# Dummy matmuls re-timed, one normalisation moved to VectorE, one row sum moved forward, a last product in column halves

## The diff under test

Dummies are added at five places (two of them behind waits for the first tile's arrival and its variance), one is taken from `WARM_GATHER` and one added to `WARM_SUM`. Tile 1 is normalised by VectorE, as tile 0 was, instead of ScalarE. `dot_x1` of tile 6 is issued within the last step's turn of the loop. The product with `w2` runs all of its first 128 columns and then all of its second, into two banks, each followed by its own `slot_rows` instruction.

```diff
-WARM_GATHER = 15
+WARM_GATHER = 14
+WARM_LANDED = 3
+WARM_MOMENTS = 2
 WARM_BIAS = 4
+WARM_POWER = 3
+WARM_NATURAL = 2
-WARM_SUM = 2
+WARM_SUM = 3
+WARM_SHIFT = 1
...
-        ffn_ps = natural_ps[:, 0:D]
+        ffn_ps = [bank[:, P:2 * P] for bank in (natural_ps, row_ps)]
...  # TensorE
+            pe.wait_ge(d_x[0], 16)
+            keep_warm(WARM_LANDED, row_ps)
+            pe.wait_ge(s_veps, 1)
+            keep_warm(WARM_MOMENTS, row_ps)
             transpose_xn(0)
...
             keep_warm(WARM_BIAS, row_ps)
-            for t in range(4, NT):
-                facts_to_natural(t)
+            facts_to_natural(4)
+            facts_to_natural(5)
+            keep_warm(WARM_POWER, row_ps)
+            facts_to_natural(6)
+            facts_to_natural(7)
+            keep_warm(WARM_NATURAL, row_ps)
             pe.wait_ge(s_natural, 1)
...
             pe.matmul(sum_ps, same_batch[:, :], expo[:, :], start=True, stop=True).then_inc(s_sum, 1)
+            keep_warm(WARM_SHIFT, natural_ps)
...
-            for f in range(NF):
-                pe.wait_ge(s_g, f + 1)
-                mm = pe.matmul(ffn_ps, gT[:, f, :], w2_in[:, f, :], start=(f == 0), stop=(f == NF - 1))
-            mm.then_inc(s_ffn, 1)
+            for c in range(NK):
+                for f in range(NF):
+                    pe.wait_ge(s_g, f + 1)
+                    mm = pe.matmul(ffn_ps[c], gT[:, f, :], w2_in[:, f, P * c:P * c + P], start=(f == 0), stop=(f == NF - 1))
+                mm.then_inc(s_ffn, 1)
...  # ScalarE
             keep_xT(0)
-            normalise_x(1)
...  # VectorE
-            def normalise_first():
+            def normalise_first(t):
...
-            scale_mean(1)
+            normalise_first(1)
...
                 mean_x1(k - 4)
+                if k == NI - 1:
+                    dot_x1(k - 4)
                 route(k - 6)
...
             shift_var_last()
-            dot_x1(NT - 2)
             dot_x1(NT - 1)
...
-            dve.wait_ge(s_ffn, 1)
-            dve.scalar_tensor_tensor(out=slot_rows[:, :], in0=ffn_ps, scalar=weight[:, 0:1], in1=bias_slots[:, :],
-                                     op0=ALU.mult, op1=ALU.add).then_inc(s_rows, 1)
+            for c in range(NK):
+                half = slice(P * c, P * c + P)
+                dve.wait_ge(s_ffn, c + 1)
+                dve.scalar_tensor_tensor(out=slot_rows[:, half], in0=ffn_ps[c], scalar=weight[:, 0:1],
+                                         in1=bias_slots[:, half], op0=ALU.mult, op1=ALU.add).then_inc(s_rows, 1)
```

More of the change, by code:

```diff
@@ L339, in transpose_xn @@
             def transpose_xn(t):
-                if t == 0:
-                    pe.wait_ge(s_xn0, 1)
+                if t < 2:
+                    pe.wait_ge(s_xn0, t + 1)
                 else:
-                    pe.wait_ge(s_xn, t)
+                    pe.wait_ge(s_xn, t - 1)
                 for k in range(NK):
@@ L496, in normalise_x @@
             def normalise_x(t):
-                act.wait_ge(s_mmean, t)
+                act.wait_ge(s_mmean, t - 1)
                 act.activation(xn[:, t, :], x1[:, D * t:D * t + D], ACT.Identity, bias=minus_mean[:, t:t + 1],
@@ L642, in _ @@
                                     bass.IndirectOffsetOnAxis(row_index[:, 0:1], 0)).then_inc(d_base, 16)
-            pool.wait_ge(s_rows, 1)
+            pool.wait_ge(s_rows, NK)
             pool.indirect_dma_start(out_rows, bass.IndirectOffsetOnAxis(row_index[:, 0:1], 0),
@@ L766, in stats_x @@
                 dve.tensor_scalar(var_eps[:, t:t + 1], mean_var[:, t, 1:2], EPS, None, ALU.add).then_inc(s_veps, 1)
-            def normalise_first():
[L769 to L772, removed]
+            def normalise_first(t):
+                dve.wait_ge(s_mean, t + 1)
+                dve.wait_ge(s_rstd, t + 1)
+                dve.tensor_scalar(xn[:, t, :], x1[:, D * t:D * t + D], mean_var[:, t, 0:1], rstd[:, t:t + 1],
+                                  ALU.subtract, ALU.mult).then_inc(s_xn0, 1)
             def scale_mean(t):
@@ L791, in accumulate @@
                     dve.wait_ge(s_acc, k)
-                    dve.wait_ge(s_xn, min(k, NT - 1))
+                    dve.wait_ge(s_xn0, 2)
+                    if k > 1:
+                        dve.wait_ge(s_xn, min(k, NT - 1) - 1)
                 dve.wait_ge(s_y, k + 1)
@@ L884, in _ @@
             finish_masks()
-            normalise_first()
+            normalise_first(0)
             stats_x(1)
```

## What the kernel has to compute

```python
# layer 1, E = 4 experts, W = ctx_2048 (its four 256 x 256 matrices)
xn = layernorm(x)
e  = minimum(clip(token_ids, 0, 12499) // 3125, 3)
g  = silu(xn @ W[e].T); u = xn @ W[e].T
x  = x + (g * u) @ W[e].T
# layer 2
z = layernorm(x)
logits = z @ Wr + br
weights, idx = top_k(logits, 32)          # in each batch of 256
tokens = sort(idx)
out = gelu(z[tokens] @ W1 + b1) @ W2 + b2 # 32 x 256 -> 1024 -> 256
x = x + z.at[tokens].add(softmax(weights) * out)
```

## Baseline

| | before |
|---|---|
| time, median of 3 (range) | 65.76 us (65.51 to 67.45) |
| profiled execution: its time / span of the trace | 65.49 / 63.7 us |
| TensorE matmul / weight load | 53.0 us (83%) / 39.0 us (61%) |
| VectorE / ScalarE / GpSimd | 38.4 / 27.7 / 34.7 us |
| `keep_warm` into `row_ps` (L337) | 25 matmuls, 550 ns mean |
| chain that ended last: VectorE / TensorE / GpSimd / DMA | 23% / 18% / 11% / 11% |

### Profiler output for the unedited kernel

The page is one execution under the profiler, slowest core; times in us unless marked ns, Lnnn a source line. Parts: engine busy times, 40 slices in busy tenths (PEclk is TensorE's granted clock), DMA queues, the critical chain, the costliest instruction groups (busy, mean ns, idle before and its releaser), DMA issues.

```text
span 63.7 us, 1237 instructions
## 1 busy us (share of the span) xinstructions
PE 53.0 (83%) x311; PEld 39.0 (61%) x313; DVE 38.4 (60%) x202; ACT 27.7 (43%) x72; POOL 34.7 (54%) x74
## 2 busy tenths in 40 slices
PE   2998999577999999999899884699997789999200
PEld 0225333357889888987899753599343569988000
DVE  3476718786788999966999979439938240000300
ACT  5600000284756476945786799940003612830000
POOL 5980887888866136893888988887006000000140
PEclk9999999999999999999999999756999999999999
DMA  0384047379576333889982202132200200000020
GB/s 0 83 284 133 0 103 239 89 250 303 182 231 211 138 124 122 206 334 355 361 297 102 85 15 82 57 108 82 82 0 0 82 0 0 0 0 0 0 72 10
DMA packets 5766, 7.68 MB, mean 121 GB/s; under 512 B 824, under 2 KB 4928, under 8 KB 5760
## 3 DMA queue, kind: packets, MB, share of 16 engines
q1 hardware_dynamic: 4896, 5.25, 25.4%
q0 software_dynamic: 864, 2.36, 11.3%
HBM read 6.43 MB, written 1.18 MB: 120 GB/s over the span
## 4 chain that ended last, share of the span: by engine, by line
issue 29%; DVE 23%; PE 18%; POOL 11%; DMA 11%; POOLq 2%; DVEq 1%
DMA x<-in_x,source 11%; PE h_ps L337 4%; DVE x L794 4%; POOL rstd L588 4%; POOL threshold L626 3%; DVE stats L762 3%; PE row_ps L337 3%; DVE gu L783 2%; DVE product L825 2%; PE row_ps L430 2%; POOLq L53 2%; PE y_ps L363 2%; POOL base_slots L641 2%; DVE mean_var L764 2%; PE xT_ps L430 1%
## 5 line engine op out<-in xcount | busy, mean ns | idle before, releaser
L354 PE MATMUL h_ps<-xT,w_it 128*128 (+1 forms) x88 | 12.5, 285 | 1.3 <-ACT xT L503 1.3
L354 PEld LDWEIGHTS h_ps<-xT,w_it 128*128 128x128 f32 x88 | 10.7, 191 | 3.2 <-issue 3.2
L363 PE MATMUL y_ps<-w_it,gu 128*128 128x256 f32 x44 | 11.5, 384 | 0.5 <-DVE gu L783 0.5
L337 PE MATMUL row_ps<-warm 128*128 128x512 bf16 x25 | 9.7, 550 | 1.3 <-DVE warm L656 1.2
L583 POOL DMA_INDIRECT x<-in_x,source x8 | 8.0, 1002 | 3.3 <-DVE source L706 1.8
L600 POOL DMA_INDIRECT out<-base,source x8 | 8.1, 1016 | 1.9 <-issue 1.3
L363 PEld LDWEIGHTS y_ps<-w_it,gu 128*128 128x128 f32 x44 | 7.5, 190 | 1.4 <-DVE gu L783 0.8
L503 ACT ACTIVATE xT<-xT_ps 128x256 f32<-128x256 f32 x8 | 3.0, 379 | 9.3 <-PE xT_ps L345 9.2
L644 POOL DMA_INDIRECT out<-slot_rows,row_index x1 | 1.0, 982 | 11.1 <-DVE slot_rows L984 11.1
L588 POOL TENSOR_TENSOR rstd<-var_eps,minus_half 128x1 f32<-128x1 f32 x8 | 4.5, 561 | 4.2 <-DVE var_eps L766 4.2
L337 PEld LDWEIGHTS row_ps<-warm 128*128 128x128 bf16 x26 | 3.0, 128 | 5.4 <-issue 3.6
(11 more groups left out here) (160 smaller groups left out, 96.5 us busy)
## 6 DMA issues: line engine op xcount, KB each, us to landing
w_it<-in_wT SPq DMA_DIRECT2D x11, 256.0 KB, 3.0
w_in<-in_w SPq DMA_DIRECT2D x2, 1024.0 KB, 8.2
wr_all<-in_wr SPq DMA_DIRECT2D x1, 128.0 KB, 3.2
b_all<-in_b SPq DMA_DIRECT2D x1, 128.0 KB
x<-in_x,source POOLq DMA_INDIRECT x8, 3.2
out<-base,source POOLq DMA_INDIRECT x8
tok<-in_tokens SPq DMA_DIRECT2D x1, 4.0 KB, 1.6
br_all<-in_br SPq DMA_DIRECT2D x1, 0.5 KB, 2.9
```

The source lines that it names most:

```text
L337: pe.matmul(bank[:, :], warm[:, 0:P], warm[:, :], start=True, stop=True)
L354: mm = pe.matmul(h_ps[k % 2][:, f, :], w_it[:, k, c, P * f:P * f + P], xT[:, c, bass.ds(first_column, P)], start=(c == 0), stop=(c == NK - 1))
L363: mm = pe.matmul(y_ps[k % 2], gu[:, k % 2, c, :], w_it[:, k, c, :], start=(c == 0), stop=(c == NK - 1))
```

## Expected

TensorE was taken to hold the kernel through the eleven steps, then a serial tail. The sum +0.3 - 0.65 - 0.6 - 0.45 - 0.15, with 0.15 back, gave -1.4 us from about 65.6: 64.25 us, range 63.5 to 65.3.

## Timing with the edit

Faster: a run takes 1.7% less time than it did.

The changed kernel takes 64.5 us (median of 5, 64.41 to 64.67); the kernel before takes 65.76 us (65.51 to 69.11 on the same chip). The ratio is 0.983, with an interval of 0.980 to 0.986. The profiled executions took 65.49 and 64.41 us, with spans of 63.7 and 62.2 us.

A forecast was written before the change was run, and what follows sets the result against it.

The forecast's parts named there:

- The mechanism of the tail: Behind the eleven steps, logits to selected rows' product: dummies after facts 5 and 7 should hold TensorE's clock at full.
- The head's loss: Ahead of the first transpose: four net added dummies start it some 0.5 us later, part absorbed; 0.3 us lost.
- the row sum moved forward: In the tail, where VectorE waits for TensorE: moving the row sum there saves its 0.45 us.
- tile 1's normalisation on VectorE: At the head: buys nothing, since TensorE gets to tile 1's transpose only after tile 0's first product.
- the head's dummies: Ahead of the first transpose: four more, net, about 0.2 us each, counted only as a loss.
- The first count: At the logits: follows its row products after about 0.7 us, not 1.37 us; 0.65 us gained in the sum.
- TensorE behind VectorE at the selections: TensorE's last selection starts at 47.32 us, VectorE's last choice ends at 46.57; about 0.6 us of this goes.
- The halves: Last product keeps 0.11 us per 128-column pass; the last eviction, split likewise, ends about 0.15 us earlier.
- The base rows' wait: Behind the selections: the base rows' gather may then wait for the last scatter, giving 0.15 us back.

## Looking back

### Why the prediction was right, and where its terms were not

The forecast was 64.25 us with a range of 63.5 to 65.3, and 52% for a gain of over 2%; 64.5 us were measured, 1.7% less than before by the ratio. The mechanism of the tail was right. The head's loss had the right size and the wrong reason, and a loss outside of the span was not in the sum at all.

Luck has a part in the number. The forecast took the one trace before, in which the clock falls, for the rule. All five executions of the kernel before that the ratio rests on took 65.51 us or more. In 4 of 14 others, on two more chips, the clock held and the time was 64.10 to 64.45 us; against those there is no gain.

**Main cause.** TensorE's clock no longer falls ahead of the logits. Before, TensorE stood still for 1.10 us between the facts, and the granted clock of the windows from 41 to 44 us was 0.50 (the 1.2 GHz level). The last facts of the kernel before, the chosen rows' index, and two of those windows (PEclk is third from the end):

```profile
40.05 0.75 PE L368 MATMUL natural_ps<-facts_back,back_row 128*128 128x24 f32 x4 [1.10 <-DVE facts_back L843]
...
47.68 0.16 DVE L955 CAST row_index<-row_ps 128x1 uint32<-128x1 f32 x1 [1.11 <-PE row_ps L441]
...
41.00:42.00 1.00, 0.93 (x4) 0.93 (x5) 0.02 (x1) 1.00 (x1) 0.89 (x1) 0.50 0.37 131
...
43.00:44.00 1.00, 1.00 (x6) 1.00 (x6) 0.90 (x5) 0.00 (x0) 0.69 (x2) 0.50 0.30 106
```

With five dummies around that hole the granted clock is 1.00 (2.4 GHz) and the chosen rows' index comes at 46.33 us for 47.68, although the steps before it run 0.35 us late. With these five dummies alone added to the kernel before, the index came at 46.51 us. With them alone taken out of the changed kernel, where the row sum moved forward leaves a hole of 0.60 us, the clock fell in the traced execution, of 66.02 us, with the index at 47.92; another took 66.07 us, and three, at mean granted clocks of 0.985 and more, took 64.43 to 64.52.

What the falls cost shows in the kernel before, over 14 executions on two chips:

| mean granted clock | executions | time |
|---|---|---|
| 0.984 to 1.00 | 4 | 64.10 to 64.45 us |
| 0.956 to 0.973 | 5 | 65.34 to 65.92 us |
| 0.938 | 1 | 66.78 us |
| 0.888 to 0.891 | 4 | 69.03 to 69.19 us |

The changed kernel had 0.987 to 1.00 in all five, and 64.41 to 64.67 us; with only the last product made whole again it had 0.986 to 1.00 in all four. It is no faster than the kernel before at its best; what it brings is that the clock held in all nine of these executions, where it held in 4 of 14 before. These are small counts. Only profiled executions have a trace, so that the executions at 0.89 lost their clock at the head is argued and not shown.

**The head: size right, reason wrong.** The forecast had the steps held by TensorE, four more dummies that cost 0.3 us, and tile 1's normalisation on VectorE that buys nothing. The ninth step's second product came 0.34 us late. But with the head's dummies put back as before, and all else of the change kept, it was still late by 0.35 us, counted from the first dummy, and the time where the clock held was 64.44 to 64.71 us. Counted so, it comes at 25.07 to 25.14 us in four traces with tile 1's normalisation on VectorE and at 24.51 to 24.75 in three without it. The normalisation takes VectorE 0.41 us, where it spent 0.16 on the mean alone. It starts at 13.20 us and pushes tile 2's statistics from 13.12 to 13.53 us; tile 2's normalisation on ScalarE then starts at 15.23 for 14.82, and the second step takes 2.19 us for 2.09. At the ninth step's second product TensorE is not ahead but waits for VectorE: 0.47 us after the change, 0.34 before. These rows are of the kernel before (14.82, 30.45) and of the changed one (13.20, 15.23):

```profile
14.82 0.60 ACT L498 ACTIVATE xn<-x,minus_mean,rstd 128x256 f32<-128x256 f32 x1 [0.40 <-DVE minus_mean L776]
...
30.45 1.13 PE L363 MATMUL y_ps<-w_it,gu 128*128 128x256 f32 x4 [0.34 <-DVE gu L783]
...
13.20 0.41 DVE L785 TENSOR_SCALAR xn<-x,mean_var,rstd 128x256 f32<-128x256 f32 x1 [0.76 <-POOL rstd L602]
...
15.23 0.60 ACT L513 ACTIVATE xn<-x,minus_mean,rstd 128x256 f32<-128x256 f32 x1 [0.65 <-DVE minus_mean L790]
```

The forecast looked at tile 1 alone and not at what stands behind it on VectorE. No run had the normalisation alone, or the head's dummies without it: that the dummies would cost less by themselves is not shown.

**The head's dummies do earn something.** They were put down as pure cost. With only six of them TensorE stood still for 4.29 us, the clock read 0.50 from 12 to 20 us, steps took 3.13 and 4.00 us, and all four executions took 67.50 to 67.81 us. With the fifteen of before in the changed kernel, one execution of four lost its clock (66.08 us at 0.940). How long the dummies last varies: the same fifteen took 5.52 us in one execution and 3.40 in another, where they left a hole of 2.39 us. Their pace, about half as fast at first in the one, points to a clock that rises at another moment. The Trainium skill, "TensorE: Matmul & The Clock Gate", section "What's actually happening", says that the chip watches TensorE's activity in a window that runs free of the kernel's start, so that the point of the rise varies from run to run. The two durations agree with it. A fixed count that fits the slow case leaves a hole in the fast one; that hole cost nothing in the execution traced. The waits for the tile's arrival and its variance are placed to spread the added dummies over it, but in no traced execution of the changed kernel did the first fourteen end early, so this is not shown at work.

**The first count.** Forecast 0.65 us: the wait for the row products fell from 1.37 to 0.86 us, 0.51.

**TensorE behind VectorE at the selections.** Forecast 0.6 us: from the start of the last choice to the index 1.47 us became 0.74, 0.73 less. The clock pays twice, once ahead of the counts and once behind them.

**The row sum moved forward.** Forecast 0.45 us: from the start of the last accumulation to the last facts going back 3.05 us (37.11 to 40.16) became 2.55 (37.51 to 40.06), 0.50 less.

**The halves.** Forecast 0.15 us: from first pass to store 4.49 us became 4.41, 0.08, and with the product whole again the time was the same (64.46 to 64.71 us).

**The base rows' wait.** Forecast 0.15 us given back: their gather started 0.56 us behind the index for 0.43, but its rows land 2.7 us behind it, at 49.6 us, and TensorE comes to their product at 49.90, so nothing was lost.

**What was missing.** These terms add up to about -1.4 us (0.40 at the last accumulation, then -0.50, -0.51, -0.73 and -0.08), and the last store indeed started 1.43 us earlier. The profiled time fell by only 1.08 (65.49 to 64.41). The difference lies outside of the span: time less span was 1.77 to 1.86 us in the profiled execution and 14 others of the kernel before, and 2.17 to 2.21 after. The forecast took span for time. The halves account for 0.1 of these 0.4 us; the source of the rest is open. With the row sum alone moved it was 1.80 to 1.86.

This also says why nothing is gained where the clock holds in both kernels: by these numbers the 0.40 us at the last accumulation and the 0.4 outside of the span then stand against 0.50 and 0.08. With the row sum alone moved, the one execution whose mean granted clock was 0.986 took 63.60 us, 0.8 less than the changed kernel's fastest; it is a single one, and the other three took 64.94 to 67.32.

### What to carry to other kernels

Where a stage is fed by thin or scattered matmuls, look at the granted clock of the stage behind it before costing anything: a fall there is paid by every matmul until the clock is back, and by the engines that wait. A fall can come in one execution and not in the next, so look at the spread and at each execution's clock, not at one trace; and count dummies for the execution in which they themselves run fastest. Work moved to another engine is costed by what stands behind it in that engine's order.

### What was not expected of the hardware

The clock fell ahead of or among the logits' row products, behind holes no longer than 0.60 us, in two traces (the row sum alone moved, and the changed kernel without its five dummies), while other executions of the same two kernels, by their mean granted clock, did not lose it. It stayed up in one traced execution with a hole of 2.39 us at the head. The length of one hole does not decide it by itself.

The granted clock in the profile can read 1.00 where the matmuls run at half the pace. Windows from 6 to 8 us of the changed kernel:

```profile
6.00:8.00 2.00, 2.00 (x6) 0.76 (x5) 1.57 (x11) 0.00 (x0) 1.34 (x2) 1.00 0.01 5
```

and of the kernel before with the five dummies alone:

```profile
6.00:8.00 2.00, 2.00 (x11) 0.88 (x9) 1.67 (x11) 0.00 (x0) 1.19 (x2) 1.00 0.04 12
```

Both read 1.00, yet the same dummies number 6 in the one and 11 in the other. Early in a kernel the pace of like matmuls is the better witness.

Time outside of the span differs by kernel: 1.77 to 1.86 us before, 2.17 to 2.21 after, and 1.83 to 2.92 with the five dummies alone; no row shows why.
